# Issuing the copies of the low parts of q and k from a second engine's DMA queue

**Trace summary.** One profiled execution on the slowest core, in us unless ns is written; L12 is line 12 of the kernel. 1 busy time (PEld: TensorE's weight loads), 2 busy tenths in 40 slices (PEclk: granted clock), 3 DMA queues, 4 the chain that ended last, 5 costly groups with the idle time before them and its releaser, 6 DMA issues.

```text
span 320.3 us, 4463 instructions; the slowest of 8 cores (310.4 to 320.3 us)
## 1 busy us (share of the span) xinstructions
PE 265.1 (83%) x1616; PEld 173.7 (54%) x1616; DVE 197.5 (62%) x421; ACT 143.2 (45%) x216; POOL 81.4 (25%) x122
## 2 busy tenths in 40 slices
PE   0599969659888888788996948999999999999960
PEld 0355535434334553343463625458889998788840
DVE  6532984951675678516579863388537356775796
ACT  0525351247665146446423315874366357553120
POOL 1670320095653014503305300004123111100001
PEclk9999996756999599787799965999999999999985
DMA  6957999511500000000000000000003213000002
GB/s 154 297 170 193 249 229 241 161 68 67 159 13 0 0 4 2 3 4 0 2 0 0 0 2 0 0 1 3 0 2 110 88 42 155 2 1 0 2 33 98
DMA packets 9233, 20.45 MB, mean 64 GB/s; under 512 B 1526, under 2 KB 3830, under 8 KB 8822
## 3 DMA queue, kind: packets, MB, share of 16 engines
q1 hardware_dynamic: 9212, 20.18, 22.4%
HBM read 11.09 MB, written 2.65 MB: 43 GB/s over the span
## 4 chain that ended last, share of the span: by engine, by line
PE 57%; DVE 11%; ACT 8%; SPq 8%; DMA 5%; POOL 5%; issue 3%; DVEq 1%; ACTq 0%; POOLq 0%
SPq L502 7%; PE acc L1378 5%; ACT gates L809 5%; PE bank L1422 4%; PE bank L1436 4%; PE bank L1217 3%; DMA k_st_r<-gates_r 3%; PE wide L1365 3%; PE bank L1241 3%; PE bank L1229 3%; PE wide L1392 3%; PE bank L1462 2%; PE bank L1458 2%; PE bank L1459 2%; POOL gates L642 2%
## 5 line engine op out<-in xcount | busy, mean ns | idle before, releaser
L623 POOL TENSOR_TENSOR rstd<-ve,neg_half 128x2 f32<-128x2 f32 (+1 forms) x22 | 16.9, 768 | 152.7 <-DVE ve L956 152.7
L809 ACT ACTIVATE gates<-wide 128x1024 f32<-128x1024 f32 (+2 forms) x48 | 40.2, 884 | 26.5 <-PE wide L1365 15.1
L1034 DVE TENSOR_REDUCE negm<-bank 128x1 f32<-128x384 f32 (+3 forms) x44 | 26.1, 635 | 21.0 <-PE bank L1312 20.9
L1039 DVE TENSOR_REDUCE negm<-wide 128x2 f32<-128x768 f32 (+3 forms) x22 | 23.8, 1122 | 12.6 <-PE wide L1312 12.4
L642 POOL TENSOR_SCALAR_AFFINE_SELECT gates<-gates 128x512 f32<-128x512 f32 x32 | 20.3, 635 | 42.3 <-ACT gates L809 42.2
L1378 PE MATMUL acc<-gates,v_sa 128*32 128x512 f32 (+3 forms) x256 | 26.6, 508 | 3.6 <-POOL gates L642 3.6
L1365 PE MATMUL wide<-q_st,k_st_r 50*128 50x512 f32 (+3 forms) x128 | 20.8, 403 | 6.4 <-ACT gates L809 6.2
L1217 PE MATMUL bank<-ident,xh 128*128 128x128 f32 x80 | 12.8, 306 | 12.4 <-DVE xh L971 9.8
L1229 PE MATMUL bank<-hT_a,gates 128*128 128x512 f32 x32 | 19.7, 761 | 2.1 <-ACT hT_a L680 2.1
L1365 PEld LDWEIGHTS wide<-q_st,k_st_r 50*128 50x128 f32 x128 | 11.5, 214 | 17.8 <-ACT gates L809 13.4
L1305 PE MATMUL wide<-k_st_r,q_st 48*128 48x128 f32 (+3 forms) x64 | 13.5, 443 | 7.1 <-DVE negm L1039 3.8
(11 more groups left out here) (193 smaller groups left out, 607.6 us busy)
## 6 DMA issues: line engine op xcount, KB each, us to landing
k_st_r<-gates_r SPq DMA_DIRECT2D x24, 128.0 KB, 7.0
q_st<-d_w SPq DMA_DIRECT2D x6, 512.0 KB, 4.4
q_st<-xh_r SPq DMA_DIRECT2D x16, 128.0 KB, 4.7
gates<-in_w_ff SPq DMA_DIRECT2D x2, 1024.0 KB, 9.6
wgates<-in_w_gates SPq DMA_DIRECT2D x1, 1536.0 KB, 12.0
d_w<-gates_r SPq DMA_DIRECT2D x3, 512.0 KB, 2.7
xs<-in_x SPq DMA_DIRECT2D x8, 128.0 KB, 5.0
q_st<-gates_r SPq DMA_DIRECT2D x8, 128.0 KB, 5.0
```

The costliest lines, as they stand in the source:

```text
L809: act.activation(heads.rearrange("p (r i) t -> p r i t", i=2), ps[:, :, 0:len(pairs) * w].rearrange("p i (r t) -> p r i t", t=w), ACT.Exp, ...
L1034: dve.tensor_reduce(negm[b][:, qb, e, m:m + per], ps[:, 0:per * w].rearrange("p (h w) -> p h w", w=w), AX.X, ALU.max, negate=True).then_in ...
L1039: dve.tensor_reduce(negm[b][:, qb, :, m:m + per], ps[:, :, 0:per * w].rearrange("p e (h w) -> p e h w", w=w), AX.X, ALU.max, negate=True). ...
```

**Old kernel.**

| what | value |
|---|---|
| time, three runs | median 321.49 us (319.19 to 332.24) |
| the profiled execution's own time | 322.01 us |
| span in its profile | 320.3 us on the slowest core (310.4 to 320.3 us) |
| TensorE busy, share of the span | 265.1 us, 83% |
| VectorE | 197.5 us, 62% |
| ScalarE | 143.2 us, 45% |
| GpSimd | 81.4 us, 25% |
| chain that ended last | PE 57%; DVE 11%; ACT 8%; SPq 8%; DMA 5%; POOL 5% |
| of it the copies issued at L502 | 7% |

**Computes.**

```python
def _self_attn(x, Wqkv, Wproj, bproj):            # T = 512 tokens, D = 256, H = 16 heads of 16
    qkv = (x @ Wqkv).reshape(B, T, 3, H, DH)
    q, k, v = (qkv[:, :, i].transpose(0, 2, 1, 3) for i in range(3))
    attn = jnp.einsum('bhtd,bhsd->bhts', q, k) * DH ** (-0.5)
    attn = jax.nn.softmax(jnp.where(causal, -jnp.inf, attn), axis=-1)
    ...
x = x + _self_attn(layer_norm(x, g1, b1), Wqkv, Wproj_sa, bproj_sa)
x = x + _cross_attn(layer_norm(x, g2, b2), cond, Wq_ca, Wkv_ca, Wproj_ca, bproj_ca)
x = x + gelu(layer_norm(x, g3, b3) @ Wff1 + bff1) @ Wff2 + bff2
# then a gated update (u, r, candidate) with tokens routed from cond, and a last layer norm
```

**Change tried.** ScalarE now issues the copies of the low parts of q and k, two for each of eight new steps in its list (`klow`, `qlow`). Each step waits until VectorE has made the low part. SyncE keeps the four copies of the high part of each step. The copy out of the ones (`0load_ones`) moves ahead of `1load_ctx` and `0load_ff` in SyncE's list, and the new step `0klow.1` waits on ScalarE for its landing (`ones_out`), as SyncE's `0k.1` does.

```diff
     "sync": (
-        "0load_x 0load_first 1load_x 0load_ctx 0load_ctxw 0load_gates 0k.0 0q.0 1load_ctx 0load_ones 0load_ff "
+        "0load_x 0load_first 1load_x 0load_ctx 0load_ctxw 0load_gates 0k.0 0q.0 0load_ones 1load_ctx 0load_ff "
...
     "scalar": (
-        "0ln1T 0table_gelu 0k.0 0q.0 0k.1 0ctxT 0v.0 1ln1T 0v.1 1k.0 0q.1 0prepare.0 1q.0 0v2 0prepare.1 1k.1 "
-        "0tokT 1table_gelu 0table_exp 1q.1 0negm.0 0split_gates.0 1ctxT 0split_gates.1 0st.0 0st.1 "
+        "0ln1T 0table_gelu 0k.0 0klow.0 0q.0 0qlow.0 0k.1 0klow.1 0ctxT 0v.0 1ln1T 0v.1 1k.0 0q.1 0qlow.1 1klow.0 0prepare.0 1q.0 1qlow.0 0v2 0prepare.1 1k.1 1klow.1 "
+        "0tokT 1table_gelu 0table_exp 1q.1 1qlow.1 0negm.0 0split_gates.0 1ctxT 0split_gates.1 0st.0 0st.1 "
...
-            def stack(name, parts, slots, dst):
+            def stack(name, hi, slots, dst):
...
-                    for p in range(2):
-                        sp.wait_ge(S[f"{name}_{('hi', 'lo')[p]}_done"], n(f"{name}_{('hi', 'lo')[p]}_done", b, f + 1))
-                        for slot in range(3):
-                            if slots[slot] == p:
-                                for e in range(2):
...
+                    sp.wait_ge(S[f"{name}_hi_done"], n(f"{name}_hi_done", b, f + 1))
+                    for slot in slots:
+                        for e in range(2):
...
-                "load_ctx": load_ctx, "q": stack("q", (q_hi, [q_lo] * B), Q_SLOTS, q_st),
-                "k": stack("k", ([k_hi] * B, [k_lo] * B), K_SLOTS, k_st),
+                "load_ctx": load_ctx, "q": stack("q", q_hi, (0, 1), q_st),
+                "k": stack("k", [k_hi] * B, (1, 2), k_st),
...
+            def stack_low(name, lo, slot, dst):
+
+                def step(b, f):
+                    if b == 0 and name == "k":
+                        act.wait_ge(consts_dve, 1)
+                        if f:
+                            act.wait_ge(ones_out, 16)
+                    act.wait_ge(S[f"{name}_lo_done"], n(f"{name}_lo_done", b, f + 1))
+                    for e in range(2):
+                        row = e * P // 2 + slot
+                        act.dma_start(dst[b][row:row + 3 * DH - slot:3, f * NP // 2:(f + 1) * NP // 2, :].bitcast(f32),
+                                      lo[e * P // 2:(e + 1) * P // 2, f, :].bitcast(f32))\
+                           .then_inc(S[f"{name}_stacked{f}_b{b}"], 16)
+                return step
```

More of the change, by code:

```diff
@@ L495, in step @@
                             sp.wait_ge(ones_out, 16)
-                    for p in range(2):
-                        sp.wait_ge(S[f"{name}_{('hi', 'lo')[p]}_done"], n(f"{name}_{('hi', 'lo')[p]}_done", b, f + 1))
-                        for slot in range(3):
-                            if slots[slot] == p:
-                                for e in range(2):
[L501 to L504, removed]
+                    sp.wait_ge(S[f"{name}_hi_done"], n(f"{name}_hi_done", b, f + 1))
+                    for slot in slots:
+                        for e in range(2):
+                            row = e * P // 2 + slot
+                            sp.dma_start(dst[b][row:row + 3 * DH - slot:3, f * NP // 2:(f + 1) * NP // 2, :].bitcast(f32),
+                                         hi[b][e * P // 2:(e + 1) * P // 2, f, :].bitcast(f32))\
+                              .then_inc(S[f"{name}_stacked{f}_b{b}"], 16)
                 return step
@@ L519, in gates_lows @@
                     sp.dma_start(w_lo[b][k].bitcast(f32), d_w[k]).then_inc(S[f"w_lo_in{k}_b{b}"], 16)
-            Q_SLOTS = (0, 0, 1)
-            K_SLOTS = (1, 0, 0)
             def maxima(b, f):
@@ L893, in _ @@
                 "ln1T": turned("ln1T", hT_a, "h1", "g1", "b1"),
-                "q": queries_high, "k": keys_high, "q2": queries2,
+                "q": queries_high, "k": keys_high, "qlow": stack_low("q", q_lo, 2, q_st), "klow": stack_low("k", k_lo, 0, k_st),
+                "q2": queries2,
                 "v": values, "ctxT": ctx_turned, "v2": values2, "tokT": tokens_turned,
```

**Forecast.** The change was taken to act in the first 70 us, on the chain to ScalarE's first exponential at 70.95 us. +5 from the ones, -3 from the vanished wait, about +2 us: 323.5 us, between 319 and 328.5.

**Outcome.** Slower: a run takes 5.3% more time than it did.

The changed kernel took 337.27 us (median of five, 333.69 to 338.52), the kernel before 321.49 us. The ratio is 1.0532, with a 95% interval of 1.0458 to 1.0606. The forecast was 323.5 us, between 319 and 328.5. In two later timings of the same kernel no core was so low, and it took 325.76 and 325.78 us, with ratios of 1.0093 (interval 0.9996 to 1.019) and 1.0148 (1.0056 to 1.024). So two amounts have to be explained: about 5 us that belong to the change, and about 11 us that came with the clock.

A forecast was written before the change was run, and what follows sets the result against it.

The forecast's parts named there:

- ScalarE would stand in front of `ctxT`: ScalarE at `0klow.1`: ones issued at about 25.3, landing at 27.9, plus 1.2 us for two issues, 29.1 us.
- the maxima would start 5 us late: TensorE's banks come free about 5 us later, moving the first maxima from 30.31 to about 35.5 us.
- the vanished wait for q's low part: The maxima's 3.19 us wait disappears, counted as -3 us, so the maxima end about 2 us late.
- would be held to 2 us later by q's last low step: `1qlow.1` stands ahead of `split_gates.0` in ScalarE's list, which starts near 64.5 instead of 62.27 us.
- the last k copies would land earlier than before: Batch 1: SyncE's queue loses about 10 us of issues, copies land some microseconds earlier, but this cannot be used.
- The issue of q's last low part at 60.87 us: Before the change: VectorE's last low part of q was said to be ready only for this issue.
- the rest of the kernel would only be shifted: The rest of the span was to shift by about +2 us.
- The gain that the change could have had: Other side: stalls fall into idle TensorE time, exponentials start at about 67 us with the earlier landing, about 317.5 us.

**Why the prediction was wrong.**

The measured ratio of 1.0532 is made up of two parts, and the larger one came with a lower granted clock of TensorE in that timing. In it, 30 of the 40 core spans of the changed kernel had a mean clock below 0.85, and their spans were 328 to 337 us; the cores with a clock of 0.90 or more, in the very same executions, had spans of 317 to 320 us. On core 1 the clock was 0.78 from 100 to 200 us against 0.91 before, and the stretch from the first exponential to the end took 256.0 instead of 244.4 us. The same kernel, timed twice more, took 325.76 and 325.78 us, with no core below 0.87 and, on core 0 of the last timing, 245.5 us for that stretch. Why the low clock met every execution of the changed kernel in one timing and none in the next two stays open. The kernel before took 319 to 322 us in four of its five executions in that first timing, so it can't be excluded that the change and the conditions of that timing brought it together; the first timing may also have been made on another chip. The idle stretch alone doesn't bring it, for ScalarE's wait put into the kernel before left TensorE idle for 5.34 us and no core fell so low. Nor does it take the change: in two of its three later timings single executions of the kernel before had cores at 0.76 to 0.85 (4 of 104 and 4 of 80 core spans).

The part that belongs to the change is 0.9% to 1.5%, some 4 to 6 us, and its cause is ScalarE's wait for the copy of the ones, which stands in its list in front of the step `ctxT` that empties TensorE's banks. With that one low step moved behind `ctxT` and the steps after it, and all eight low steps still in ScalarE's list, the kernel took 321.0 us (322.82 us for the kernel before beside it), a ratio of 0.9977 (0.9921 to 1.0032). With that wait alone, and all low copies still in SyncE's queue, it took 325.35 us, a ratio of 1.0155 (1.0061 to 1.025). On cores with a mean clock of 0.90 or more the change costs 5.5 to 6 us (319.4 and 319.7 against 313.4 and 314.2 us beside them) and the wait alone about 4.3 (318.3 against 314.1); so 1 to 2 us seem to come only when the wait and the low steps stand together.

The steps of the prediction, one by one:

- That ScalarE would stand in front of `ctxT` until the ones had landed and were followed by two issues, to about 29 us, came out: `ctxT` began at 29.61 us. Part of it was luck. The ones were issued at 23.58 and not at 25.3 us, since the low copies of q no longer stood in front of them, and took 4.80 and not 2.63 us.
- That the maxima would start 5 us late fell short: they started 7.9 us late in the first timing (38.05 against 30.14 us) and 8.7 us late in the last. The forecast moved ScalarE's delay over to TensorE one to one. But TensorE had been idle, its clock was at 0.50 behind the gap (from 30 to 35 us in the last timing), and the four products there took 3.75 instead of 1.95 us. With products in the gap they took 1.95 us, the maxima came at 37.14 us, and cores with a clock of 0.90 or more were about 1 us faster at the end; the time of the whole wasn't.
- That the vanished wait for q's low part would give most of it back was partly right. It had been 2.14 us on core 1, and in the last timing it was gone; the maxima, begun 8.7 us late, ended 4.1 us late. The forecast was 2. The 4.6 us given back are more than the wait itself, since before the change TensorE's clock was low behind that wait too: 0.66 from 45 to 60 us on core 1 before, 1.00 in the last timing, and the next four products of 128x512 took 3.78 and 1.98 us.
- That `split_gates.0`, the ScalarE step on which GpSimd's second split and so the first exponential wait, would be held to 2 us later by q's last low step, and that the last k copies would land earlier than before, is the step that failed for the change itself: +2 us was forecast, +5.9 came. In the last timing ScalarE was through with q's low step and the small one behind it at about 64.7 us and waited a further 1.28 us for the last k copies, which landed 5.9 us later than before (65.93 against 60.00 us). What was overlooked is that ScalarE also makes the high parts, and makes them behind its own low steps. It computed nothing for 6.19 us: it stood until VectorE had made the low part of batch 1's first half of k (44.57 us), and then issued two copies. VectorE makes that low part behind its first maxima, which came 8.7 us late. So ScalarE's next step, the high part of the feed-forward weights, began at 46.22 instead of 35.88 us, the last high part of k at 53.37 instead of 43.50 us, and SyncE had issued its copies by 57.79 instead of 52.48 us. That SyncE was held until about 30 us and sent the feed-forward weights 3 us later cost nothing there: before the change that step waited for the weights, and after it for the low part. The clock of the first timing added to this: there the last low step of q came at 68.92 us and did hold `split_gates.0`, which began at 70.78 us.
- In the same step a line was misread. The issue of q's last low part at 60.87 us was taken for the time at which VectorE had made that part. VectorE had made it by 57.93 us; SyncE was busy with the four high copies in front of it (slowest core before):

```profile
57.25 0.68 DVE L998 TENSOR_TENSOR gates_r<-bank,xh_r 128x512 fp32r<-128x512 f32 x1
...
57.91 2.90 SPq L502 DMA_DIRECT2D q_st<-xh_r  x4
```

- That the rest of the kernel would only be shifted is the step that took the measured time out of the range. It was right when the clock was as before (245.5 against 244.4 us) and wrong in the first timing (256.0 us), which cost about 11 us. The forecast had no case in which the clock of a later stage changes, and its range of 319 to 328.5 us held the two later timings and not the first.
- The gain that the change could have had is not there. SyncE's queue was relieved of sixteen issues, and without the wait the time was the same. The Trainium skill, "DMA: Bandwidth & Descriptors", Rules for kernel authors, says that spreading DMAs over the issuing engines brings no bandwidth, since they share the same DMA engines, and saves only issue time. The runs are in line with it: 0.9977 with the low parts in a second queue and no wait. The DMA engines of core 1 had been busy for a share of 0.92 already from 31 to 38 us before the change. And the issue time saved in SyncE's queue came to less than 1 us at the last k copies (50.80 against 51.65 us), since ScalarE's waits made the last high part 3.1 us later.

**What to carry to other kernels.**

When a DMA issue moves to an engine that also computes, its waits move into that engine's order: put it behind the steps that free other engines' buffers and behind those that feed other queues, not where its data are first needed, and look through every engine and queue whose next step waits on the held engine. An issue time in a queue doesn't say when its data were ready: look for what the queue did just before. Before a difference of some per cent is explained, compare the granted clock of the stretches that the change doesn't touch; if it differs there, time the same kernel again before looking for a mechanism.

**What the runs showed of the hardware.**

The granted clock has a third value beside 0.5 and 1.00: 0.81. All eight cores had it for 107 to 118 us between 38 and 198 us in the profile of one timing of the changed kernel; in the profiles of the same kernel taken later no core had it for more than two single microseconds. It does not always take a whole die: in one execution of that timing cores 0, 1, 6 and 7 had mean clocks of 0.91 and cores 2 to 5 of 0.82 to 0.83.

A gap of 5.07 us on TensorE was followed by four products in 3.75 us, where 1.95 us had been usual; with ten passes of 4.46 us in the gap, of which 1.40 us were left empty, the same four took 1.95 us.

The copy of 32 KB of ones took 2.63 us before the change, about 2.5 us with the wait alone (issued at 25.90, landed by 28.44 us), 3.5 us in the last timing of the change (24.83, 28.30) and 4.8 us in the first (23.58, 28.38). What makes the difference isn't shown: six copies of 128 KB had been issued just before it both when it took 2.5 us and when it took 4.8, in the second case two of them from ScalarE's queue.
